# Interaction network kernel: two accumulator banks for the second layer, one bank shared by two helper tiles, a new order on ScalarE, and filler products on TensorE at the start

**Profiler page.** How to read it: one execution, slowest core, us unless ns; L and a number is a source line. 1 busy time by engine, 2 the same in 40 slices (tenths; PEclk the granted TensorE clock), 3 DMA queues, 4 the chain that set the end, 5 groups by cost and what they waited for, 6 DMA issues and landing times.

```text
span 523.1 us, 5439 instructions
## 1 busy us (share of the span) xinstructions
PE 508.2 (97%) x1890; PEld 346.3 (66%) x1890; DVE 459.2 (88%) x346; ACT 446.1 (85%) x542; POOL 479.0 (92%) x164
## 2 busy tenths in 40 slices
PE   3989999999999999999999999999999999999996
PEld 1356766767667676766767676677666767676674
DVE  4899898989989899998989999999898989999762
ACT  1789989898998989889898998989899898998951
POOL 0399999999999999999999999999999999999991
PEclk9999999999999999999999999999999999999999
DMA  7945555342555424455433455534355542442000
GB/s 268 415 198 202 202 212 200 138 165 111 208 202 210 184 96 158 177 211 202 171 154 107 192 202 211 200 112 159 143 211 202 203 165 91 178 187 91 0 1 20
DMA packets 13850, 88.40 MB, mean 169 GB/s; under 512 B 2176, under 2 KB 4608, under 8 KB 5760
## 3 DMA queue, kind: packets, MB, share of 16 engines
q1 hardware_dynamic: 13824, 88.06, 43.6%
HBM read 87.79 MB, written 0.26 MB: 168 GB/s over the span
## 4 chain that ended last, share of the span: by engine, by line
PE 95%; ACT 1%; DMA 1%; issue 1%; DVE 1%; POOL 0%; SPq 0%; DVEq 0%; ACTq 0%
PE acc L252 31%; PE acc L270 18%; PE acc L257 18%; PE acc L258 18%; PE u L305 3%; PE acc L266 1%; PE acc L263 1%; PE acc L262 1%; PE acc L333 1%; DMA xn<-in_x_near 1%; PE acc L294 1%; ACT h L540 0%; POOL w_lo L499 0%; DVE prod L406 0%; ACT h L535 0%
## 5 line engine op out<-in xcount | busy, mean ns | idle before, releaser
L505 POOL TENSOR_TENSOR lo<-prod,hi 128x1536 fp32r<-128x1536 f32 (+1 forms) x157 | 473.2, 3062 | 12.7 <-ACT hi L515 12.7
L515 ACT ACTIVATE hi<-prod 128x1536 fp32r<-128x1536 f32 (+1 forms) x157 | 202.7, 1309 | 38.1 <-DVE prod L372 35.9
L257 PE MATMUL acc<-hi,w_hi 128*128 128x512 f32 x407 | 222.9, 548 | 0.0
L372 DVE TENSOR_TENSOR prod<-xf,h 128x2048 f32<-128x2048 f32 x64 | 146.3, 2286 | 24.7 <-PE acc L270 22.4
L252 PE MATMUL acc<-prod,w1s 128*128 128x512 f32 x328 | 162.6, 595 | 2.2 <-issue 1.3
L258 PE MATMUL acc<-hi,w_lo 128*128 128x512 f32 x407 | 160.3, 394 | 0.0
L372 DVE TENSOR_TENSOR prod<-xn,h 128x2048 f32<-128x2048 f32 x64 | 129.7, 2026 | 7.1 <-PE acc L270 3.9
L270 PE MATMUL acc<-lo,w_hi 128*128 128x512 f32 x407 | 120.3, 395 | 0.0
L257 PEld LDWEIGHTS acc<-hi,w_hi 128*128 128x128 f32 x407 | 76.7, 189 | 48.3 <-issue 35.5
L258 PEld LDWEIGHTS acc<-hi,w_lo 128*128 128x128 f32 x407 | 76.7, 189 | 48.1 <-issue 37.4
L270 PEld LDWEIGHTS acc<-lo,w_hi 128*128 128x128 f32 x407 | 77.0, 189 | 18.5
(11 more groups left out here) (51 smaller groups left out, 270.4 us busy)
## 6 DMA issues: line engine op xcount, KB each, us to landing
xn<-in_x_near SPq DMA_DIRECT2D x30, 1536.0 KB, 6.4
xf<-in_x_far SPq DMA_DIRECT2D x32, 1024.0 KB, 6.7
xn<-in_x_near SPq DMA_DIRECT2D x4, 512.0 KB, 5.8
xt<-in_x_cols SPq DMA_DIRECT2D x16, 128.0 KB, 6.1
xn<-in_x_near SPq DMA_DIRECT2D x1, 1024.0 KB, 9.5
w1s<-in_w SPq DMA_DIRECT2D x2, 512.0 KB, 10.7
out<-w0b_res SPq DMA_DIRECT2D x1, 258.0 KB, 2.8
w0a<-in_w_straight SPq DMA_DIRECT2D x1, 256.0 KB, 3.8
```

Source lines behind the costliest of these rows:

```text
L257: pe.matmul(acc[:, :], w_hi[t], hi[:, place, t, :], start=False, stop=False)
L372: dve.tensor_tensor(prod[:, n % RING, 0:whole, :], fields[:, 0:whole, :], by.unsqueeze(1).broadcast_to([P, whole, CHUNK]), ALU.mult).then_ ...
L505: pool.tensor_tensor(lo[:, place, some, :], prod[:, place, some, :], hi[:, place, some, :].bitcast(F32), ALU.subtract).then_inc(lo_ready, 1)
L515: act.activation(hi[:, n % RING, some, :], prod[:, n % RING, some, :], ACT.Copy).then_inc(hi_ready, 1)
```

**Old kernel.**

| | before |
|---|---|
| median of three runs | 525.14 us |
| the profiled execution | 525.03 us, span 523.1 us |
| PE busy | 508.2 us (97%), 1890 instructions |
| PE's weight loads busy | 346.3 us (66%) |
| DVE busy | 459.2 us (88%) |
| ACT busy | 446.1 us (85%) |
| POOL busy | 479.0 us (92%) |
| share of PE in the chain that ended last | 95% |
| PE busy in 0 to 8 us, 8 to 16 us | 1.93 us, 6.18 us |
| POOL's second subtraction of the second layer's weights starts | 26.04 us |
| last second-layer granule closed, to the end | about 512 us to 523.1 us |

**Reference program.**

```
def _cin(x, Ws, bs):                      # x: (512, 32, 32) float32
    B, F, D = x.shape
    h = x
    directs = []
    n_layers = len(Ws)                    # W0 (128, 32*32), W1 (128, 64*32), W2 (1, 64*32)
    for i, (W, b) in enumerate(zip(Ws, bs)):
        O = W.shape[0]
        H = h.shape[1]
        z = jnp.einsum('bhd,bmd,ohm->bod', h, x, W.reshape(O, H, F))
        z = jax.nn.relu(z + b[None, :, None])
        if i < n_layers - 1:
            half = O // 2
            h, direct = (z[:, :half, :], z[:, half:, :])
        else:
            direct = z
        directs.append(direct)
    out = jnp.concatenate(directs, axis=1)
    return jnp.sum(out, axis=-1)          # (512, 129)
```

**Modification.** The second layer gets two accumulator banks, used in turn by even and odd chunks. The copied fields and the stacked product share one bank. The stacked product is made once for two chunks (16 fields of each in 32 rows), from an input of its own, `x_pair`; its weights fill one tile for each of the two chunks, and `x_near` has five tiles instead of six. One tile of granule 1 is now split through `prod_d` as one of granule 3 was. Chunk 0 has one more split tile by POOL, the last chunk one less. ACT has another order in a chunk. The loads and weight sums at the start are cut differently, and PE has 26 products of a zeroed 128x128 tile between its first tiles. The transposes at the end go to `acc0`. Cut to its core:

```diff
-T0 = GROUP + 1
+
+T0 = GROUP + 2
 T1 = 2 * ROT
-X4, NEAR, STACK = 0, 1, 1 + GROUP
-NEAR_TILES = STACK + 1
+X4, NEAR = 0, 1
+NEAR_TILES = NEAR + GROUP
+
+STACKED = 3 * FIELDS
 ...
-OPENING_SPLIT = ((0, 0, 2, 2, 2), (3, 2, 2, 2, 3))
-
-CLOSING_SPLIT = (0, 3, 3, 3, 3)
+OPENING_SPLIT = ((0, 1, 2, 2, 2), (3, 2, 2, 2, 3))
+
+CLOSING_SPLIT = (0, 2, 3, 3, 3)
 MOST = max(SPLIT)
 
 LAYER1 = ((0, 0), (0, 1), (1, 0), (1, 1))
 
-DVE_GRANULE = 3
-DVE_TILES = 1
-LEAVE1_AFTER = RING - 2
+DVE_GRANULES = (1, 3)
 U_AFTER = 3
 
 
+IDLE_PRODUCTS = ((10, 3, 7, 0), (0, 6, 0, 0))
+
+
 def dve_split(i, j):
-    return DVE_TILES if i and j == DVE_GRANULE else 0
+    return int(i > 0 and j in DVE_GRANULES)
+
+
+def dve_number(i, j):
+
+    return len(DVE_GRANULES) * (i - 1) + DVE_GRANULES.index(j) + 1
+
+
+def dve_place(j):
+    return DVE_GRANULES.index(j)
 ...
+        xp = sb("xp", [STACKED, 2, CHUNK])
+        stack = sb("stack", [STACKED, CHUNK], F32R)
 ...
-        acc1 = psum("acc1", [P, CHUNK])
-        fields4 = psum("fields4", [P, CHUNK])
-        spare = psum("spare", [P, CHUNK])
+        acc1 = [psum(f"acc1{place}", [P, CHUNK]) for place in range(2)]
+
+        shared = psum("shared", [P, CHUNK])
         u = psum("u", [P, CHUNK])
         h1 = psum("h1", [P, 2, CHUNK])
-        prod_d = psum("prod_d", [P, DVE_TILES, CHUNK])
-
-        w0_loaded = [sem(f"w0_loaded{part}") for part in range(2)]
+        prod_d = psum("prod_d", [P, CHUNK])
 ...
             load_near_part(0, 0, NEAR + 1, opening_loaded[0])
             load_w0(0, slice(0, 1))
-            load_w0(1, slice(1, T0))
-            load_near_part(0, NEAR + 1, NEAR + 3, opening_loaded[1])
-            load_near_part(0, NEAR + 3, NEAR_TILES, xn_loaded[0])
-            sp.dma_start(b0s[:, :], b0).then_inc(b0_loaded, 16)
+            load_near_part(0, NEAR + 1, NEAR + 2, opening_loaded[1])
+            load_w0(1, slice(1, 3))
+            load_near_part(0, NEAR + 2, NEAR_TILES, xn_loaded[0])
+            load_w0(2, slice(3, T0))
+            load_pair(0, slice(0, FIELDS))
             load_near_part(1, 0, NEAR + 1, opening_loaded[2])
             load_near_part(1, NEAR + 1, NEAR_TILES, xn_loaded[1])
+            sp.dma_start(b0s[:, :], b0).then_inc(b0_loaded, 16)
             load_w1(0)
             load_w1(1)
 ...
+                    d, at = dve_number(i, j), dve_place(j)
+                    pe.wait_ge(hi_d_ready, d)
+                    pe.matmul(acc[:, :], w_hi[whole], hi_d[:, at, :], start=False, stop=False)
+                    pe.matmul(acc[:, :], w_lo[whole], hi_d[:, at, :], start=False, stop=False)
+                    pe.wait_ge(lo_d_ready, d)
+                    pe.matmul(acc[:, :], w_hi[whole], lo_d[:, at, :], start=False, stop=False)
 ...
             def opening(i, acc):
 
                 for t in range(GROUP):
-                    if i == 0 and t < 2:
-                        pe.wait_ge(w0_summed, t + 1)
+                    for _ in range(IDLE_PRODUCTS[i][t]):
+                        pe.matmul(prod_d[:, 0:P], v[:, 0:P], v[:, 0:P], start=True, stop=True)
+                    if i == 0:
+                        pe.wait_ge(w0_summed, (t + 1) // 2 + 1)
                     if t < GROUP - 1:
                         pe.wait_ge(opening_ready, (GROUP - 1) * i + t + 1)
                     else:
                         pe.wait_ge(prod_ready, i + 1)
                     pe.matmul(acc[:, :], w0a[:, t, :], prod[:, i, t, :], start=t == 0, stop=False)
-                pe.wait_ge(stack_prod_ready, i + 1)
-                pe.matmul(acc[:, :], w0a[0:FIELDS, GROUP, :], first_stack[:, :], start=False,
+                pe.wait_ge(stack_prod_ready, 1)
+                pe.matmul(acc[:, :], w0a[0:FIELDS, GROUP + i, :], first_stack[:, :], start=False,
                           stop=True).then_inc(granule_done, 1)
 ...
-                    pe.matmul(acc0[:, :], w0_hi[0:3 * FIELDS, GROUP, :], stack[:, :], start=False,
+                    pe.wait_ge(stack_lo_ready, (i + 1) // 2)
+                    pe.matmul(acc0[:, :], w0_hi[0:STACKED, GROUP + (i + 1) % 2, :], stack[:, :], start=False,
                               stop=True).then_inc(granule_done, 1)
-                if i == last:
-
-                    pe.wait_ge(h1_ready, 6 * chunks)
-                    pe.wait_ge(direct0_ready, chunks)
-                elif i:
-
-                    pe.wait_ge(h2_ready, i)
-                    pe.wait_ge(direct1_ready, i)
+                if i > 1:
+
+                    pe.wait_ge(h2_ready, i - 1)
+                    pe.wait_ge(direct1_ready, i - 1)
                 for j in range(1, GRANULES):
                     if i == 0 and j in (1, 3):
                         pe.wait_ge(w1_loaded[j // 2], 16)
-                    if i == 0 and j in (2, 3):
-
-                        pe.wait_ge(w_lo_ready, j + 1)
-                    layer1(i, j, acc0 if i == last else acc1)
+                    if i == 0:
+                        pe.wait_ge(w1_lo_ready, j)
+                    layer1(i, j, acc1[i % 2])
 ...
+            def make_stack_product(p):
+
+                dve.wait_ge(pair_ready, p)
+                dve.wait_ge(xp_loaded, 16 * (p + 1))
+                dve.tensor_tensor(shared[0:STACKED, :], shared[0:STACKED, :], xp[:, 1, :],
                                   ALU.mult).then_inc(stack_prod_ready, 1)
 
-            def make_stack_lo(i):
-                dve.wait_ge(stack_hi_ready, i)
-                rows = slice(2 * FIELDS, 3 * FIELDS)
-                dve.tensor_tensor(stack[rows, :], spare[rows, :], stack[rows, :].bitcast(F32),
+            def make_stack_lo(p):
+                dve.wait_ge(stack_hi_ready, p)
+                rows = slice(2 * FIELDS, STACKED)
+                dve.tensor_tensor(stack[rows, :], shared[rows, :], stack[rows, :].bitcast(F32),
                                   ALU.subtract).then_inc(stack_lo_ready, 1)
 ...
             for i in range(chunks):
                 if 0 < i < last:
                     layer0(number(i, 0), i + 1)
-                    rows = slice(0, 3 * FIELDS)
-                    dve.tensor_tensor(spare[rows, :], xn[rows, (i + 1) % XN_RING, STACK, :], fields4[rows, :],
-                                      ALU.mult).then_inc(stack_prod_ready, 1)
                 for j in range(1, GRANULES):
                     which, far = LAYER1[j - 1]
                     dve.wait_ge(h1_ready, 6 * i + (6 if which else 2))
@@ -460,11 +493,13 @@
                         fields = xn[:, i % XN_RING, NEAR:NEAR + GROUP, :]
                     multiply(number(i, j), fields, h1[:, which, :], dve_split(i, j))
                     if dve_split(i, j):
-                        multiply_d(i, fields, h1[:, which, :])
-                    if i and j == DVE_GRANULE + 1:
-                        make_lo_d(i)
-                    if 0 < i < last and j == 2:
-                        make_stack_lo(i)
+                        multiply_d(i, j, fields, h1[:, which, :])
+                    if i % 2 and i < last and j == 1:
+                        make_stack_product((i + 1) // 2)
+                    if i % 2 and i < last and j == 2:
+                        make_stack_lo((i + 1) // 2)
+                    if i and j - 1 in DVE_GRANULES:
+                        make_lo_d(i, j - 1)
 ...
                 for j in range(i == last, GRANULES):
-                    if i == 0 and j in (2, 3):
-                        some = slice((j - 2) * T1 // 2, (j - 1) * T1 // 2)
-                        pool.wait_ge(w_hi_ready, j)
-                        pool.tensor_tensor(w1_lo[:, some, :], w1s[:, some, :], w1_hi[:, some, :].bitcast(F32),
-                                           ALU.subtract).then_inc(w_lo_ready, 1)
+                    if i == 0 and j in (1, 3):
+                        pool.wait_ge(w_hi_ready, 2 + j // 2)
+                        for quarter in range(j - 1, j + 1):
+                            some = slice(quarter * GROUP, (quarter + 1) * GROUP)
+                            pool.tensor_tensor(w1_lo[:, some, :], w1s[:, some, :], w1_hi[:, some, :].bitcast(F32),
+                                               ALU.subtract).then_inc(w1_lo_ready, 1)
 ...
+            def copy_pair(p):
+
+                act.wait_ge(xp_loaded, 16 * (p + 1))
+                act.wait_ge(prod_ready, number(2 * p - 1, 0) + 1)
+                act.activation(shared[0:STACKED, :], xp[:, 0, :], ACT.Copy).then_inc(pair_ready, 1)
+
+            def make_stack_hi(p):
+                act.wait_ge(stack_prod_ready, p + 1)
+                if p > 1:
+
+                    act.wait_ge(granule_done, number(2 * p - 2, 0) + 1)
+                act.activation(stack[:, :], shared[0:STACKED, :], ACT.Copy).then_inc(stack_hi_ready, 1)
 ...
             act.wait_ge(b0_loaded, 16)
             for i in range(chunks):
                 leave_hidden0(i, 0)
                 if 0 < i < last:
                     make_hi(i, 0)
+                if i % 2 and i < last:
+                    copy_pair((i + 1) // 2)
+                if i:
```

(104 more changed lines are left out.)

78 lines of the change are left out of this document (39 added, 39 removed).

**Estimate beforehand.** The prediction took TensorE to bound the steady part: 525.1 us, less 5.3 for the added split tiles and 1.3 at the opening, gives 518.5 us, 8 times in 10 between 515.5 and 523.0.

**Effect.** New time over old: 1.091, so slower.

The changed kernel takes 572.99 us (median of four runs, 572.16 to 574.30), the kernel before 525.33 us beside it: ratio 1.091, 95% interval 1.0886 to 1.0934. The profiled execution has a span of 570.6 us and a mean granted TensorE clock of 0.971; before it was 523.1 us and 0.999.

The account below looks back on a forecast made before the run.

Parts of the forecast that it names:

- TensorE bounds the steady part: Steady part: TensorE is the limit, on the chain of waits for 95% of the span, with no idle from 100 to 200 us.
- One more tile split per chunk saves 5.3 us: Chunks 0 to 30: a split tile costs TensorE 0.69 us instead of 0.86, so 31 x 0.17 = 5.3 us less.
- POOL, ScalarE and VectorE have time for it: Steady chunk, TensorE at 15.48 us: POOL needs 15.35, ScalarE about 14.7, VectorE near 14.6, so the added tile fits.
- The second accumulator bank "gives ACT's new order room": Second layer (layer 1): its second bank removes a wait costing TensorE almost nothing, but gives ScalarE's new order room; no separate gain.
- The slower case at 528 us: Odd chunks: ScalarE's copy, VectorE product, second copy delay `hi`; POOL, TensorE idle over 0.6 us beyond the saving; slower, chance 0.12.
- The opening gains 1.3 us: Start: filler products shorten the first layer's opening records, and fewer bytes and quartered second-layer weights bring granules forward; 1.3 us.
- The 518.5 us: Whole kernel: forecast time, 525.1 - 5.3 - 1.3 us, tail unchanged; faster by over 0.2% given chance 0.82.

**Why the prediction was wrong.**

It forecast 518.5 us, faster; measured were 573.0 us, slower. The main cause is the new order of ScalarE's in-order list against VectorE's. With one tile through `prod_d` in each chunk, the new order on ScalarE took 573.2 us and the order of the kernel before 522.0 us, all else the same: 51.2 us. With two tiles, as in the change, ScalarE's old order took 550.6 us, and with VectorE's new subtraction moved behind granule 3's product as well, 517.9 us: the whole loss is in the two orders.

How the order costs this much is read from the timelines. In each chunk the two engines hand work to each other several times. The new order puts the last reads of the single first-layer accumulator behind the rounding of granules 1 and 2. VectorE waits for the direct rows (34.3 us in all) ahead of its product of granule 3, ScalarE then waits for that product, comes late to the accumulator, and TensorE may not begin the next first-layer group: 15 waits, 38.5 us.

- **TensorE bounds the steady part.** Right for the kernel before (PE 100.00 us busy of 100), and right again when the orders fit (100.00 of 100). In the changed kernel it did not hold: 93.10 of 100 us.
- **One more tile split per chunk saves 5.3 us.** The mechanism is right, the size somewhat off. Under the old order with the subtraction late, two granules took 517.9 us and one granule 522.0: 4.1 us for 31 tiles, 0.13 us each where 0.17 was summed. In the changed kernel this gain drowned: with the added tile taken out it took 573.2 us, as with it.
- **POOL, ScalarE and VectorE have time for it.** As sums this was right: at 517.9 us they were busy 99.41, 95.55 and 93.67 us of 100. But busy sums say nothing of the order in which three in-order engines meet.
- **The second accumulator bank "gives ACT's new order room".** This is the step that failed. In its sum the prediction gave the new order no cost, and gave only the second layer's second bank as a reason. The first layer has one accumulator still, and it is this one whose last read the new order delays. At 330.53 us ScalarE ends that read, at 330.63 TensorE starts, after 2.16 us of standing still. The read moved forward over one rounding alone gave 542.3 us. The accumulator is where TensorE's wait shows, and not by itself the cause: with both its reads put first and the rest of the new order kept, the kernel took 580.5 us. The other way round, the kernel before with granule 1 rounded ahead of the second hidden half and the direct rows read behind granule 2 took 579.8 us, and there TensorE waited mainly for the single accumulator of the second layer (26.0 us). What the runs show in place of "room" is 51.2 us lost to ScalarE's order.
- **The slower case at 528 us.** It rightly named handovers between ScalarE and VectorE, but took the paired stack's round trip for the danger and put 0.6 us on each odd chunk. With the old order and one granule through `prod_d`, the paired stack costs nothing that shows (522.0 us). Two chunks lose 3.5 us (34.7 us against 31.2), and TensorE stands still before the first-layer group.
- **The clock was not in the sum.** TensorE's mean granted clock fell to 0.971. An estimate from rows: (1 - 0.971) x 570.6 = 16.5 us of full speed lost, beside 38.5 us of waits; added to the 517.9 us of the kernel without these waits, this gives 572.9 us, where 573.0 were measured. That it meets so closely is in part luck: some 1.9 us of the 16.5 fall within the waits and are counted twice, and the 517.9 us hold 1.0 us of lost clock of their own ((1 - 0.998) x 515.5), so about 3 us stay open. The granted clock was 0.50 from 296 to 298 us after 2.6 us without work, with one-pass products 0.42 us apart instead of 0.23, and 1.00 after the wait of 2.16 us that ended at 330.63 us. The Trainium skill, page "TensorE: Matmul & The Clock Gate", Part 1, says that the array falls to 1.2 GHz when idle and that gaps within a kernel can make it oscillate between its two levels. By that rule, the trace agrees at the first of these two waits, and shows no fall at the second.
- **The opening gains 1.3 us.** Right: the first product of the first steady group starts at 33.51 us instead of 34.82. Without the filler it starts at 34.46, so most of it comes from the products of zeros. The old order with one granule, which has the whole new opening and no more tiles split in all than before, is 2.9 us faster than before, more than twice what was forecast for the opening. Of this 1.45 us is there at the first steady group (33.37 us against 34.82) and 0.5 us in the tail (from the last second-layer product to the end 6.4 us, 513.9 to 520.3, against 6.9 us, 516.2 to 523.1, and not from about 512 us); the rest stays open.
- **The 518.5 us.** The kernel with both orders put right took 517.9 us, close to the forecast. That is in part luck: the split tiles gave 1.2 us less than summed, and the rest 1.6 us more.

Putting the reads of the first-layer accumulator back first, with VectorE's list left as changed, took 580.5 us: VectorE then waited 31.4 us for the rounding of the added tile and 38.5 us for that of the stack. With the reads of the second layer's accumulator put back ahead of granule 4's rounding as well, it took 561.2 us. With ScalarE's old order complete and only VectorE's subtraction for granule 1 ahead of granule 3's product, the kernel took 550.6 us and VectorE waited 57.3 us for the tiles rounded by ScalarE; behind that product, 517.9 us. In the changed kernel VectorE waits only 0.5 us in all before these subtractions. So the new order on ScalarE served the early subtraction, and cost more elsewhere; the old order needs the subtraction late. Not tried are the new ScalarE order with a second bank for the first layer's accumulator, and the new order with VectorE's sum of the direct rows moved behind granule 3's product. So how much of the 51.2 us comes by the accumulator and how much by VectorE's wait for the direct rows, or by the later emptying of the second layer's accumulator, stays open.

**What to carry to other kernels.**

When work is reordered on one of several in-order engines, list for each single-buffered tile who reads it last and where that read now stands, and for each handover whether the other engine's list asks for it at the same point; sums of busy time show neither. In this loop, where the four engines were busy for 90 to 100 us of 100 before the change, a wait of 2 us went round: it delayed the partner's next product, and came back to the first engine. Before dropping a change that adds handovers, try the consumer one long operation later: here one subtraction moved was the difference between 550.6 and 517.9 us.

**What the runs showed of the hardware.**

- In the changed kernel TensorE's first wait lasted 5.87 us; of the next 14, eight lasted 2.15 to 2.16 us and six 2.56 to 2.58 us, from the third wait on in turn. In the first 1.5 us of work after the first wait and after each of the six longer ones the granted clock was 0.50 to 0.51; after seven of the eight shorter ones it was 1.00, and after the other (at 90.45 us) 0.60. At half clock the work went on for about 3 us after the wait that ended at 295.94 us, and for more than 5 us after the one that ended at 54.69 us (0.50 from 54 to 60 us). This alternation of dear and cheap waits was not expected, and its reason stays open.
- The 26 products of zeros at the start shortened the first pair of real product records from 2.05 us (in the kernel before) to 1.10 us, and were worth 3.7 us by the medians (573.0 against 576.7 us), though the two kernels were timed against their own runs of before (525.3 and 525.1 us). Only 0.95 us of it shows at the first steady group (33.51 against 34.46 us); where the rest lies stays open.
- The costliest groups of operations of ScalarE, VectorE and GpSimd kept their mean durations within 2% (GpSimd's two within 0.5%: 3502 ns against 3515, 2394 against 2404) while the kernel slowed by 9%, so the time was not lost to these operations slowing each other.
